# Reordering one load and three steps of a two-layer decoder on eight cores

**Profile.** How to read it: one execution, slowest core, us unless ns; L and a number is a source line. 1 busy time by engine, 2 the same in 40 slices (tenths; PEclk the granted TensorE clock), 3 DMA queues, 4 the chain that set the end, 5 groups by cost and what they waited for, 6 DMA issues and landing times.

```text
span 166.5 us, 3530 instructions; the slowest of 8 cores (163.7 to 166.5 us)
## 1 busy us (share of the span) xinstructions
PE 152.4 (92%) x1303; PEld 103.7 (62%) x1308; DVE 128.9 (77%) x376; ACT 95.0 (57%) x218; POOL 29.3 (18%) x72
## 2 busy tenths in 40 slices
PE   6779999997999989999999999999997969999882
PEld 2235953544556645667776766757973648899781
DVE  0478799488697698996999998879999978774660
ACT  3179067553762554199876979486843564656021
POOL 3082366781000110030002000500003000000100
PEclk9999999999999999999999999999999999999999
DMA  4519995000000000000000000000000000000000
GB/s 94 189 63 269 315 357 218 4 4 0 4 0 4 0 4 0 0 2 0 4 0 0 4 2 0 0 4 2 0 0 0 0 4 0 0 0 4 0 2 16
DMA packets 1833, 6.53 MB, mean 39 GB/s; under 512 B 331, under 2 KB 664, under 8 KB 1432
## 3 DMA queue, kind: packets, MB, share of 16 engines
q1 hardware_dynamic: 1528, 6.15, 11.3%
q10 hardware_dynamic: 288, 0.16, 0.5%
HBM read 6.24 MB, written 0.07 MB: 38 GB/s over the span
## 4 chain that ended last, share of the span: by engine, by line
PE 56%; DVE 25%; ACT 6%; issue 5%; DMA 4%; POOL 3%; DVEq 0%; ACTq 0%
PE banks L1034 13%; PE banks L1049 9%; PE banks L1267 6%; PE banks L976 5%; DMA X<-in_x 4%; DVE mx L1434 3%; PE banks L946 3%; PE banks L1256 2%; PE banks L1249 2%; POOL rs L375 2%; PE banks L907 2%; PE banks L789 2%; DVE st L1323 2%; PE banks L794 1%; DVE X L1398 1%
## 5 line engine op out<-in xcount | busy, mean ns | idle before, releaser
L375 POOL TENSOR_TENSOR rs<-ve,half 128x2 f32<-128x2 f32 (+3 forms) x14 | 12.3, 882 | 121.9 <-DVE ve L1466 33.3
L794 PE MATMUL banks<-dense 128*128 128x512 bf16 (+1 forms) x79 | 23.0, 399 | 1.7 <-POOL dense L365 1.3
L1034 PE MATMUL banks<-xhl,uphl 128*128 128x512 f16 x96 | 23.3, 379 | 0.0
L1049 PEld LDWEIGHTS banks<-w_dn,hid 128*128 128x128 f32 x128 | 16.3, 191 | 3.6 <-issue 2.4
L641 ACT ACTIVATE turned<-banks,gate 128x128 f32<-128x128 f32 x60 | 17.2, 381 | 1.7 <-PE banks L1049 1.3
L1049 PE MATMUL banks<-w_dn,hid 128*128 128x128 f32 x128 | 17.2, 277 | 0.6 <-issue 0.3
L574 ACT ACTIVATE turned<-banks 103x1024 f32<-103x1024 f32 (+1 forms) x16 | 12.3, 809 | 9.4 <-PE banks L959 9.4
L1434 DVE TENSOR_REDUCE mx<-banks 128x8 f32<-128x616 f32 x16 | 12.6, 795 | 5.9 <-PE banks L907 5.9
L794 PEld LDWEIGHTS banks<-dense 128*128 128x128 bf16 x83 | 8.4, 111 | 9.8 <-issue 5.0
L1034 PEld LDWEIGHTS banks<-xhl,uphl 128*128 128x128 f16 x96 | 9.2, 98 | 8.1 <-issue 0.4
L1552 DVE SCALAR_TENSOR_TENSOR hid<-banks,queries 128x512 f32<-128x512 f32 x16 | 10.9, 684 | 1.8 <-ACT queries L630 1.8
(11 more groups left out here) (281 smaller groups left out, 311.9 us busy)
## 6 DMA issues: line engine op xcount, KB each, us to landing
bias<-in_rows SPq DMA_DIRECT2D x1, 1152.0 KB, 12.9
w_up<-in_up SPq DMA_DIRECT2D x1, 1024.0 KB, 10.3
w_heads<-in_heads SPq DMA_DIRECT2D x1, 1024.0 KB, 15.4
w_mid<-in_mid SPq DMA_DIRECT2D x1, 676.0 KB, 5.8
X<-in_x SPq DMA_DIRECT2D x2, 256.0 KB, 6.1
w_dn<-in_down SPq DMA_DIRECT2D x1, 512.0 KB, 11.2
w_ffn<-in_ffn SPq DMA_DIRECT2D x1, 512.0 KB, 13.5
early<-in_early SPq DMA_DIRECT2D x1, 487.0 KB, 7.2
```

What stands on the lines that cost most here:

```text
L375: pool.tensor_tensor(o, i, half[0:o.shape[0], 0:o.shape[1]], ALU.pow).then_inc(done, 1)
L794: mm(B(o)[:, 0:width], dense[:, 0:P], dense[:, 0:width], start=True, stop=True)
L1034: ins = mm(o, uphl[:, w, e, FE * s:FE * s + FE], xhl[:, x, SEQ * b:SEQ * b + SEQ], start=(p == 0), stop=(p == 2))
L1049: ins = mm(B(DOWN_BANK[n % 2])[:, P * i:P * i + P], hid[:, n % 2, P * i:P * i + P], w_dn[:, e, :], start=True, stop=True)
```

**Starting point.**

| what | us |
|---|---|
| time, median of 3 runs | 168.89 |
| profiled execution, its own time | 168.24 |
| its span, slowest core (fastest core 163.7) | 166.5 |
| busy PE / DVE / ACT / POOL | 152.4 / 128.9 / 95.0 / 29.3 |
| DVE split of two quarters of the expert weights, from 37.55 | 1.24 |
| negation of the maxima of half 1 (L1446), from 36.55, POOL's `bias_x(1)` from 35.82 for 1.27 | 0.57 |
| the same negation of half 2, from 44.58, POOL idle | 0.18 |

**Reference program.**

```python
x = x + L0_attn(layernorm(x))     # scan over 512 tokens: S = lam*S + k v^T, o = q S, rms norm, @ o_w.T
x = x + L0_xattn(layernorm(x), ctx)   # 16 heads of 8, 77 keys: q = x@Wq.T, k,v = ctx@Wkv.T,
                                      # softmax(q k * 8**-0.5) v @ Wout.T + bout
x = x + L0_ffn(layernorm(x))      # 8 experts, top 2: silu(x@up_a) * (x@up_b) @ down, weighted by gates
x = x + L1_attn(layernorm(x))     # moving average, gated attention
x = x + L1_xattn(ctx, layernorm(x))   # 8 heads of 64, keys are X and context
x = x + L1_ffn(layernorm(x))      # ternary weights, 8-bit activations, gelu
```

**Modification.** SyncE issues `early` when X's first half has landed, not right behind X's second half. On POOL the inverse root of the context's variance goes ahead of `bias_x(1)`, which also waits for the thirteenth maximum. On DVE the first maximum of each pass of the loop goes ahead of the splitting of weights, which matters for `h == 1` alone; and the normalisation of half 0 goes ahead of adding the output of half 1.

```diff
@@ block.sync
             sp.dma_start(X[:, TB:2 * TB, :], a["x"][:, TB:NT, :]).then_inc(l_x[1], 16)
+            sp.wait_ge(l_x[0], 16)
             sp.dma_start(early[:, :], a["early"]).then_inc(l_early, 16)
 
             sp.wait_ge(l_early, 16)
-            sp.wait_ge(l_x[0], 16)
             sp.wait_ge(l_x[1], 16)
@@ block.gpsimd
             small()
+            rsqrt(cmv[:, 3:4], cmv[:, 2:3], ctx_ve, 1, ctx_rs)
+            pool.wait_ge(s_used, 13)
             bias_x(1)
             pool.tensor_tensor(bias[:, BH:BH + D], bias[:, BH:BH + D], bias[:, BMX + 512:BMX + 640], ALU.add).then_inc(bias_added, 1)
...
-            rsqrt(cmv[:, 3:4], cmv[:, 2:3], ctx_ve, 1, ctx_rs)
             for h in range(HALF):
                 rstd_half(h)
@@ block.vector
             for h in range(HALF - 1):
+                max0(4 * h + 4)
                 if h == 1:
                     low_weights(0, 0)
                     low_weights(0, 1)
-                max0(4 * h + 4)
                 if h == 2:
                     divide0(0, 0)
                 max0(4 * h + 5)
@@ block.vector
             variances2(0)
+            normal2(0)
             add_out0(1)
             variances2(1)
-            normal2(0)
             normal2(1)
```

**Effect.** Change in run time: -1.4%.

The changed kernel takes 166.24 us (median of 5 runs, 166.21 to 166.69), the kernel before 168.76 beside it; the ratio is 0.9859, 95% interval 0.9828 to 0.9889, that is 2.4 us less (1.9 to 2.9). The difference of the medians is 2.5; differences from here on are given by the ratio unless two times are named. The profiled execution took 166.21 us, its span is 164.4 us (166.5 before).

What follows compares the result with a forecast made beforehand. The prediction took the first 60 us as one dependency chain through DVE, PE, ACT and POOL; gains of 0.7 + 0.8 + 0.3 + 0.3 = 2.1 us, 2.0 reaching the end, gave 166.9 us, range 165.8 to 168.0.

Steps and rivals of the forecast that it cites:

- The load: Start of the kernel: with the first cross attention's weights held back, X was estimated to arrive 0.7 us earlier.
- The feared late weights: Rival at the load: weights take 7.2 us again, land at 13.1, PE stands 1.5 us; about 169.5 us; slower 0.06.
- about 10 us: Landing time claimed for the held weights, issued at about 5.9, ahead of their first user, PE at 11.59.
- The maximum: PE stood 0.88 us for a maximum behind two weight halves; moving it ahead was to gain 0.8 us.
- the bias addition: On POOL, beside DVE's negations of the maxima: moving it was to shorten two negations by some 0.5, counted as 0.3 us.
- of which I count 0.3: Of some 0.5 us lost by two negations beside POOL, only 0.3 counted, as PE still has products to finish.
- The normalisation: First half's normalisation put into DVE's 1.15 us wait before adding the output; PE's 0.51 wait for it shrinks, gaining 0.3.
- the loss that the forecast had counted at 0.2: At the normalisation: the following half was to slip 0.2 us, leaving a gain of 0.3.
- The forecast's sum of 2.1: All four moves together: 0.7 + 0.8 + 0.3 + 0.3 = 2.1 us, of which 2.0 was expected to reach the end.

**Why the prediction was right, and which of its terms were off.**

Forecast were 166.9 us, in a range of 165.8 to 168.0, and 2.0 us less than before; measured were 166.24 and 2.4 us less (ratio 0.9859, 0.9828 to 0.9889). Direction and range held. The main cause is the load: with the first attentions' weights, which had been issued right behind X, held back until X's first half had landed, and nothing else changed, the kernel went from 168.68 to 167.48 us (ratio 0.9928), half of the gain. The other half is the wait of PE for one maximum (0.87 us) and for one normalisation (0.24 us), both gone; with the changed kernel's load alone put back, it took 167.70 us against 168.73 before (ratio 0.9929).

**The load, forecast at 0.7 us: mechanism right, but the load was worth 1.2 (0.8 to 1.6 by the interval).** The forecast read from the bytes moved that the first weights travelled beside X. They did: in the four profiles without anything third in the queue, behind X's two halves, the slowest core had X's first half at 5.63, 5.87, 6.08 and 6.16 us; in the three that had the weights there, at 6.59, 6.55 and 6.90. The means differ by 0.74, the forecast's 0.7; that it fits so closely is partly luck, since the arrival varies by some 0.5 us from one execution to the next. Two variants say what of the bytes counts. With 676 KB more issued as the fourth transfer of the kernel before nothing changed (168.69 us, ratio 1.0004). With the 512 KB of the down projection third in the changed kernel, in place of the held weights, X came at 6.98 on the slowest core, and the kernel took 167.78 us. So in these runs the transfer right behind X took part of X's time with either content, and one further back did not. The Trainium skill (DMA: Bandwidth & Descriptors, section Queues, rings and completion order) states that each of the 16 engines consumes a queue in order while later data may finish first. The trace agrees: 936 KB had moved by 6.56 us before, when X's first half was complete, against 667 KB of X and the two small loads, so at least 269 KB were of the weights behind it.

**What the forecast missed in the load is PE's clock.** The page of before showed the clock full throughout, and the forecast took that for the rule. It was the exception: in 25 of the 28 timed runs of the kernel before in the later comparisons at least one core had a mean granted clock below 0.992; in the 26 of the three variants with a third transfer, 25 had one too; in the 16 timed runs of the four kernels with nothing third in the queue, none had. With the load put back, one late core's PE ran out of filler products at 6.57 us, stood 1.76 us until X's statistics were made, and its clock was 0.50 (1.2 GHz) from 12 to 14 us; the way from X to the first negation took 22.93 us in place of 22.41.

How much of the 1.2 us that is differs by core and execution. On the core that ended last, the way from X to the first negation was longer than 22.41 us by nothing in the profile of before, by 0.46 in the one with 676 KB more in fourth place and by 0.20 in the one with the load put back, 0.22 in the mean. So arrival and clock together make 0.96 us in the profiles, inside the 0.8 to 1.6 of the timed runs; the profile of before was also one of the faster executions (168.24 us, against medians of 168.68 and 168.73). What PE must have done for its clock to fall stays open: one core stood 0.73 us for X and its clock fell, another stood 1.58 us and kept it. Shown is only that the fall goes with the load in third place.

**The feared late weights did not come.** The forecast's way to a slower kernel was that the held weights still take 7.2 us and stop PE. They took 3.3 us on the slowest core of the changed kernel, landed at 8.9, and PE used them at 10.6. The forecast's "about 10 us" was a safe estimate. The later loads cost next to nothing: POOL waited 0.60 us for the bias rows on the slowest core, where it had waited 0.56 for DVE before, and 0.81 on core 4, which was not the slowest.

**The maximum, forecast at 0.8 us, and the bias addition, at 0.3: the sum was 0.87 and the split was wrong.** The forecast took PE's wait for one maximum (to be made before two weight halves are split) and two slow negations beside POOL's bias addition as separate gains. Both remove the same wait. DVE did the negations, then 1.24 us of weight splitting, then the maximum for which PE stood 0.88 us. With the bias addition moved and the maximum left, the stretch between the second and third negation falls from 8.03 to 7.40 us; with the maximum moved and the bias addition left, to 7.15; with both, to 7.16. So either one alone is worth 0.6 or 0.87, and the bias addition adds nothing to the maximum's move. The failing step is "of which I count 0.3": after the maximum moved, DVE waits for PE there (0.87 us idle), and a slower negation ends in that idle time. Adding the terms was the error; this one belonged at nought. The time of the kernel with the bias addition put back, 166.59 us, lies 0.35 above the 166.24 of the changed kernel, but all its parts from the first negation to the end are the same, and in its profile X had come 0.53 us later.

**The normalisation, forecast at 0.3 us, gave 0.24.** It was moved ahead of adding the second half's output, for which DVE had waited 1.15 us for PE. The forecast took the first half's inverse root for ready through that wait. It was not: POOL ended it at 56.92, 0.81 us into the 1.15, and the normalisation could fill only what was left. So the output is added some 0.2 us late. PE's wait of 0.51 for the first half is gone, and 0.26 came back before the second half: the loss that the forecast had counted at 0.2.

The sum so reads 0.74 + 0.22 + 0.87 + 0.24 = 2.07 us, against 2.4 measured (1.9 to 2.9). The forecast's sum of 2.1 came as near only because two errors cancel: 0.3 too much for the bias addition, and nothing for the clock. One more thing is left open: whether X's delay on a late core comes from its own weights alone or also from its neighbour's, since all cores run one program and no run separated the two.

**What to carry to other kernels.**

If a transfer would still arrive in time when issued later, don't issue it right behind the input that starts the whole chain: here the bytes in the next place of the queue took time from that input, and bytes further back did not. Before adding up the gains of several moves, ask whether two of them shorten the same wait; then the second may be worth nothing, as here, however slow the instruction that it spares looks. And look at the granted clock of all cores in all timed runs, and not in the profiled one alone, where a late input leaves PE without work.

**What the runs showed of the hardware that was not expected.**

**One core of a pair gets X early, its neighbour late.** In the profile before, cores 1, 3, 5 and 7 began on X at 3.67 to 4.00 us, cores 0, 2 and 6 at 6.24 to 6.59, and core 4 had the second half only at 7.25. In other executions the roles were swapped. Holding the weights left the early cores at 3.8 to 4.1 us, so its gain is on the late ones, which set the time. The Trainium skill (HBM Reference, section Specifications (TRN2)) states that two cores share an HBM domain's bandwidth; the pattern is compatible with it, though the shares were not equal here (by 6 us core 1 had moved 1026 KB, core 0 791), and no run had a core alone.

**The slow negation ended with POOL's addition.** Before, the 0.57 us negation ended at 37.12 and POOL's addition at 37.09; the next negation (37.16, 0.39 us) ended at 37.55 and POOL's next addition at 37.50. The Trainium skill (SBUF — State Buffer, section SBUF: two separate sides) calls the port pair that DVE and GpSimd share an exclusive lock, held for a whole instruction. The trace agrees in that both negations ended within 0.05 us of POOL's instruction; with the bias addition put back they did so again (36.02 and 36.44, against POOL's 35.98 and 36.39). That a lower rate is excluded is argued from these ends, not tested. In the kernel after, the maximum and the reciprocals, which read PSUM, took their usual 0.79 and 0.95 us beside the same addition at 44.57 to 45.84.
